# Listing tokens by expert: VectorE builds both one-hot rows, and an expert's two weights share a transfer

**Trace summary.** How to read it: one execution, slowest core, us unless ns; L and a number is a source line. 1 busy time by engine, 2 the same in 40 slices (tenths; PEclk the granted TensorE clock), 3 DMA queues, 4 the chain that set the end, 5 groups by cost and what they waited for, 6 DMA issues and landing times. The chain is left out here.

```text
span 4862.4 us, 92864 instructions
## 1 busy us (share of the span) xinstructions
PE 4269.3 (88%) x30824; PEld 3210.9 (66%) x30824; DVE 2234.9 (46%) x5679; ACT 1695.8 (35%) x3695; POOL 2147.2 (44%) x2596
## 2 busy tenths in 40 slices
PE   6999799965679999599979997999999995699991
PEld 5877566643158887489857774666666664588881
DVE  4554466467435543355545544555555556200002
ACT  2444255432013332233324443555555551121220
POOL 1110222124986665476544434666666661511104
PEclk9999899965579999799989998999999995799995
DMA  1000000000049999888800004333333321355553
GB/s 49 0 0 1 25 11 9 5 28 26 0 144 306 305 304 245 209 290 298 279 18 0 0 1 137 79 101 101 102 100 71 98 67 50 115 186 182 187 169 116
DMA packets 317744, 536.30 MB, mean 110 GB/s; under 512 B 38896, under 2 KB 159728, under 8 KB 306544
## 3 DMA queue, kind: packets, MB, share of 16 engines
q1 hardware_dynamic: 176880, 336.44, 20.6%
q0 software_dynamic: 107264, 136.38, 12.2%
q10 hardware_dynamic: 33408, 60.83, 3.3%
HBM read 376.23 MB, written 140.51 MB: 106 GB/s over the span
## 5 line engine op out<-in xcount | busy, mean ns | idle before, releaser
L1668 POOL DMA_INDIRECT L_ffn_xin<-zs,L_ffn_listed x464 | 454.6, 980 | 690.4 <-PE L_ffn_bank L1678 613.1
L1693 PE MATMUL L_ffn_bank<-L_ffn_xT,L_ffn_w 128*128 128x256 f32 x2816 | 658.5, 384 | 19.4 <-issue 11.4
L398 POOL TENSOR_TENSOR L_xattn_p<-L_xattn_p,L_xattn_rsum 128x1024 f32<-128x1024 f32 x256 | 484.7, 1893 | 272.8 <-DVE L_xattn_rsum L466 270.4
L1693 PEld LDWEIGHTS L_ffn_bank<-L_ffn_xT,L_ffn_w 128*128 128x128 f32 x2816 | 524.5, 193 | 84.5 <-issue 12.0
L1704 PE MATMUL L_ffn_bank<-L_ffn_w,L_ffn_hid 128*128 128x256 f32 x2048 | 484.0, 381 | 10.1 <-issue 10.0
L433 DVE TENSOR_REDUCE L_xattn_negmax<-L_xattn_scores 128x2 f32<-128x1024 f32 x256 | 313.1, 1223 | 380.1 <-PE L_xattn_scores L540 380.1
L1733 ACT ACTIVATE L_ffn_xT<-L_ffn_bank 128x512 f32<-128x512 f32 x232 | 138.5, 597 | 968.0 <-DVE L_ffn_yo L1854 649.9
L1704 PEld LDWEIGHTS L_ffn_bank<-L_ffn_w,L_ffn_hid 128*128 128x128 f32 x2048 | 391.1, 191 | 66.5 <-issue 12.5
L1916 POOL DMA_INDIRECT L_ffn_back<-ys,L_ffn_slots x320 | 317.4, 992 | 221.1 <-issue 72.5
L1854 DVE COPY L_ffn_yo<-L_ffn_bank 128x512 f32<-128x512 f32 x232 | 160.4, 691 | 547.9 <-PE L_ffn_bank L1704 540.7
L1003 ACT ACTIVATE L_attn_pT<-L_attn_bank 128x384 f32<-128x384 f32 x512 | 223.5, 488 | 379.5 <-PE L_attn_bank L1092 379.5
(11 more groups left out here) (310 smaller groups left out, 8955.6 us busy)
## 6 DMA issues: line engine op xcount, KB each, us to landing
L_ffn_w<-in_L_ffn_w SPq DMA_DIRECT2D x80, 1024.0 KB, 5.2
ys<-L_ffn_yo ACTq DMA_DIRECT2D x232, 256.0 KB, 4.7
L_ffn_w<-in_L_ffn_w SPq DMA_DIRECT2D x192, 256.0 KB, 5.0
kv<-kv_k_row SPq DMA_DIRECT2D x128, 256.0 KB, 3.7
kv<-kv_v_row SPq DMA_DIRECT2D x128, 256.0 KB, 3.7
L_xattn_mask<-in_L_xattn_mask POOLq DMA_DIRECT2D x256, 128.0 KB, 2.5
L_xattn_kT<-kv SPq DMA_DIRECT2D x16, 2048.0 KB, 9.9
L_xattn_v<-kv SPq DMA_DIRECT2D x16, 2048.0 KB, 15.4
```

The source lines that it names most:

```text
L398: pool.tensor_tensor(p[:, s % 4, :, :], p[:, s % 4, :, :], rsum[:, s % 2, :, None].to_broadcast([P, 2, c.keys]), ALU.mult).then_inc(n_read ...
L1668: pool.indirect_dma_start(xin[j % U][:, t, :], None, zs, bass.IndirectOffsetOnAxis(ap=listed[:, 2 * j + t:2 * j + t + 1], axis=0)).then_in ...
L1693: e = pe.matmul(out[:, u * RB:(u + 1) * RB], w1[c % U][:, cc, rows], xT[c % 2][:, cc, :], start=cc == 0, stop=cc == DC - 1)
```

**Starting point.**

| what | before |
|---|---|
| median of 3 runs | 4859.64 us |
| the profiled execution | 4864.15 us, span 4862.4 us |
| list of layer 0: first `hot_low` to the listing read from PSUM | 1186.67 to 1389.63 us |
| GpSimd, `hot_low`, mean of 320 | 801 ns |
| TensorE busy, 1200 to 1300 us (list) | 63.55 of 100 us, granted clock 0.50 |
| TensorE busy, 1450 to 1500 us (blocks of layer 0) | 50.00 of 50 us, granted clock 1.00 |
| DMA engines, 1450 to 1500 us | share 0.96, 295 GB/s |
| VectorE, a reduction over 128x1024 float32 (L433) | mean 1223 ns |

**Reference program.**

```python
# layer 0: 64 experts, 8 per token, hidden width 128, and a shared expert
g = jax.lax.ragged_dot(x_sorted, we_gate, group_sizes)
u = jax.lax.ragged_dot(x_sorted, we_up, group_sizes)
o = jax.lax.ragged_dot(jax.nn.silu(g) * u, we_down, group_sizes)
y = jnp.zeros_like(x_flat).at[tok].add(o * w_sorted[:, None])
...
# layer 1: 8 experts, 2 per token, hidden width 1024
h = jax.nn.relu(jnp.einsum('bsd,fd->bsf', x, w1[e]))
y = jnp.einsum('bsf,df->bsd', h, w2[e])
out = out + combine[..., e, None] * y
```

**Modification.** VectorE now makes `hot_low` for all choices of a tile (8 or 2) with one broadcast comparison, in two buffers by tile; the token's number is multiplied into `hot_high` instead. GpSimd takes no part in the list. In layer 0 the two weight matrices of an expert lie side by side in DRAM and in SBUF, and come in one transfer of 384 KB, issued when the block four earlier has finished its second matmuls. Layer 1 keeps its weight transfers.

```diff
-        hot_low = sb("hot_low", [P, RING, P], F16)
+        hot_low = sb("hot_low", [P, 2, K, P], F16)
...
+            w_all = [sb(f"w_{i}", [P, DC * W1 + NF * D]) for i in range(U)]
+            w1 = [w[:, 0:DC * W1].rearrange("p (c f) -> p c f", c=DC) for w in w_all]
+            w2 = [w[:, DC * W1:].rearrange("p (f d) -> p f d", d=D) for w in w_all]
...
+                def load_both(g, c):
+                    if exists(g, c):
+                        ex = expert(sp, g, c)
+                        sp.wait_ge(y_ready, number_of(g, c) + 1)
+                        sp.dma_start(w_all[c % U][:, :], ins["w"][bass.ds(ex, 1), :, :].rearrange("e p f -> p (e f)")).then_inc(w1_in[c % U], 16)
...
                 def body(g, c):
-                    load_w1(g, c + U + 1)
-                    load_w2(g, c + U)
+                    if moe0:
+                        load_both(g, c + U)
+                    else:
+                        load_w1(g, c + U + 1)
+                        load_w2(g, c + U)
...
             def _(pool):
-                pool.wait_ge(spots_ready, 1)
-                for i, (tile, k) in enumerate(picks):
-                    if i >= RING:
-                        pool.wait_ge(added, i - RING + 1)
-                    pool.tensor_scalar(hot_low[:, i % RING, :], iota[:, 0:P], low_f[:, tile, k:k + 1], token[:, tile:tile + 1], ALU.is_equal, ALU.mult).then_inc(low_made, 1)
...
-                for i in range(LISTED):
-                    pe.wait_ge(low_made, i + 1)
+                for i, (tile, k) in enumerate(picks):
+                    pe.wait_ge(low_made, tile + 1)
                     pe.wait_ge(high_made, i + 1)
-                    pe.matmul(list_ps[:, 0:NH], hot_low[:, i % RING, :], hot_high[:, i % RING, :], start=i == 0, stop=i == LISTED - 1).then_inc(added, 1)
+                    pe.matmul(list_ps[:, 0:NH], hot_low[:, tile % 2, k, :], hot_high[:, i % RING, :], start=i == 0, stop=i == LISTED - 1).then_inc(added, 1)
...
                 for i, (tile, k) in enumerate(picks):
+                    if k == 0:
+                        if tile >= 2:
+                            dve.wait_ge(added, (tile - 1) * K)
+                        dve.tensor_tensor(hot_low[:, tile % 2, :, :], iota[:, None, 0:P].to_broadcast([P, K, P]), low_f[:, tile, :, None].to_broadcast([P, K, P]), ALU.is_equal).then_inc(low_made, 1)
                     if i >= RING:
                         dve.wait_ge(added, i - RING + 1)
-                    dve.tensor_scalar(hot_high[:, i % RING, :], iota[:, 0:NH], high_f[:, tile, k:k + 1], None, ALU.is_equal).then_inc(high_made, 1)
+                    dve.tensor_scalar(hot_high[:, i % RING, :], iota[:, 0:NH], high_f[:, tile, k:k + 1], token[:, tile:tile + 1], ALU.is_equal, ALU.mult).then_inc(high_made, 1)
```

More of the change, by code:

```diff
@@ L1571, in expert_phase @@
         owner_taken = sem("p_owner_taken")
-        spots_ready = sem("p_spots_ready")
         low_made = sem("p_low_made")
@@ L1577, in expert_phase @@
         e_done = sem("p_e_done")
-        w1 = [sb(f"w1_{i}", [P, DC, W1]) for i in range(U)]
-        w2 = [sb(f"w2_{i}", [P, NF, D]) for i in range(U)]
+        if moe0:
[3 more added lines that the diff above has]
+        else:
+            w1 = [sb(f"w1_{i}", [P, DC, W1]) for i in range(U)]
+            w2 = [sb(f"w2_{i}", [P, NF, D]) for i in range(U)]
         xin = [sb(f"xin{i}", [P, TT, D]) for i in range(U)]
@@ L1643, in load_w2 @@
                         sp.dma_start(w2[c % U][:, :, :], ins["w2"][bass.ds(ex, 1), :, :].rearrange("e p (f d) -> p (e f) d", d=D)).then_inc(w2_in[c % U], 16)
+                def load_both(g, c):
[3 more added lines that the diff above has]
+                        sp.dma_start(w_all[c % U][:, :], ins["w"][bass.ds(ex, 1), :, :].rearrange("e p f -> p (e f)")).then_inc(w1_in[c % U], 16)
                 sp.wait_ge(owner_taken, 1)
                 for c in range(U):
-                    load_w1(0, c)
-                    load_w2(0, c)
-                load_w1(0, U)
-                def body(g, c):
-                    load_w1(g, c + U + 1)
-                    load_w2(g, c + U)
+                    if moe0:
+                        load_both(0, c)
+                    else:
+                        load_w1(0, c)
+                        load_w2(0, c)
+                if not moe0:
+                    load_w1(0, U)
+                def body(g, c):
+                    if moe0:
+                        load_both(g, c + U)
+                    else:
+                        load_w1(g, c + U + 1)
+                        load_w2(g, c + U)
                 over_blocks(sp, body)
@@ L1699, in down @@
                         pe.wait_ge(hid_ready, HID0 + j * HP + HP)
-                        pe.wait_ge(w2_in[c % U], round_of(g, c) * 16 + 16)
+                        if not moe0:
+                            pe.wait_ge(w2_in[c % U], round_of(g, c) * 16 + 16)
                         pe.wait_ge(yo_ready, j + 1)
@@ L1805, in _ @@
                 dve.tensor_tensor(high[:, :, :], high[:, :, :], odd[:, :, :], ALU.bitwise_or)
-                dve.tensor_copy(low_f[:, :, :], low[:, :, :]).then_inc(spots_ready, 1)
+                dve.tensor_copy(low_f[:, :, :], low[:, :, :])
                 dve.drain()
@@ L2062, in layout @@
         "L0_ffn_br": np.broadcast_to(g["L0_ffn_b_router"], (P, 64)),
-        "L0_ffn_w1": chunked(gate_up), "L0_ffn_w2": chunked(g["L0_ffn_we_down"]),
+        "L0_ffn_w": np.concatenate([chunked(gate_up), chunked(g["L0_ffn_we_down"])], axis=2),
         "L0_ffn_ws1": by_rows(shared_gate_up), "L0_ffn_ws2": g["L0_ffn_ws_down"],
```

**After the run.** Run time went down by 2.3%.

The changed kernel took 4748.44 us (median of 9 runs) against 4858.53 us (median of 10 runs of the kernel before): the ratio is 0.9774, 95% interval 0.9763 to 0.9784, so 2.3% faster. One of the nine runs took 7207.97 us at a mean granted clock of 0.552, where the other eight took 4740.78 to 4753.47 us at 0.920 to 0.928; it is a slow run, and the ratio compares fast runs alone. The profiled execution took 4754.78 us, its span is 4753.1 us, 109.3 us less than the span before.

What follows compares the result with a forecast made beforehand. The prediction took the list, paced by GpSimd, to bound the kernel while it is made, and TensorE the blocks. 4859.6 - 85 - 22 + 5 = 4758 us, 8 times in 10 between 4715 and 4805.

Steps and rivals of the forecast that it cites:

- The list of layer 0: Making layer 0's list, 256 pairs in 32 tiles: from 203 us to about 118 us, 85 us saved.
- 0.27 us for a row of `hot_high`: VectorE's rows in the list: ten in 2.67 us, 0.27 each, with the second operation expected to cost nothing.
- 1.3 us for the comparison of a whole tile: VectorE making eight `hot_low` at once, 1024 elements a partition: taken as 1.3 us, between estimates of 1.36 and 1.22.
- an allowance for TensorE: Layer 0's list: 0.50 us matmuls back to back would make 128 us, partly overlapping fill, so 118 rather than 110.
- The list of layer 1: Making layer 1's list, 64 pairs, 51 us: a tile of two at some 0.9 us, 29 us in all, 22 saved.
- The joined weight transfer: Weight loads in the blocks: fewer transfers gain nothing; joined landing in 9.4 us instead would end near 4920 us.
- 5 us allowed for stalls: Blocks of layer 0: weights are requested later and arrive in time by a small margin, so 5 us is added.
- The reason given: Blocks: TensorE is the bound, 3.03 us a block and busy throughout, so fewer transfers gain nothing.
- the landing of 384 KB: Joined weight load in the blocks: lands in 5.6 us, needed 5.9 us after issue.
- The sum: Whole kernel: 4859.6 less 85 and 22 for the lists, plus 5 for stalls, gives 4758 us.

**Why the prediction was right, and which of its terms were off.**

**The main cause.** The kernel was faster because the rows of `hot_low`, which set the pace of a list that every block has to wait for, moved from GpSimd to VectorE. GpSimd took 0.80 us for a row; VectorE ran the very same instruction in 0.22 us. With that move, with no batch and no moved multiplication, the kernel took 4746.99 us against 4856.56, a ratio of 0.978 (0.9759 to 0.98; the whole change: 0.9774). That kernel kept the joined weight transfer, which gave nothing by itself, and the room for two tiles of `hot_low`, which could not have helped GpSimd: it was busy without a pause before. In layer 0 the list fell from 203.0 us to 116.3 us by the move and to 111.5 us by the whole change; in layer 1 the whole change took it from 50.0 to 24.7 us. The Trainium skill, "GPSIMD Engine Reference", Engine selection, names VectorE for elementwise work on a tile, and calls GpSimd about twice as slow with two input tensors but roughly line-rate with one. For rows of 128 elements the traces bear out the choice and not the last part: the same instruction with one input tensor took 0.80 us there and 0.22 us on VectorE, a factor of 3.6, and the measurement decides.

**The list of layer 0: predicted 118 us, 85 us saved; measured 111.5 and 91.5.** The prediction took VectorE for the bound, with 3.45 us for a tile of eight choices, and the tile took 3.46. That this agrees so well was luck: two terms behind it were off and cancelled. It counted 0.27 us for a row of `hot_high` and expected the multiplication, which became the second operation of this row, to cost nothing. That step failed: the rows start 0.29 us apart, and 0.23 us apart in the kernel that leaves the multiplication out, so the multiplication costs 16 us of list. The 0.27 us had been read from rows with one operation that VectorE made while GpSimd ran beside it. And the prediction took 1.3 us for the comparison of a whole tile, where 1.15 us was measured. What made 118 us of the 110 us that VectorE's work came to was an allowance for TensorE, priced at 0.50 us a matmul back to back. That was too dear: eight matmuls took 2.72 us, of which the last one's length is 0.52, so they start 0.31 us apart, and in each tile TensorE waited 0.73 us for VectorE.

**The list of layer 1: predicted 29 us, 22 us saved; measured 24.7 and 25.3.** The mechanism held, as VectorE was busy for 27.22 of the 28 us from 4042 to 4070 us; a tile of two took 0.76 us and not 0.9.

**The joined weight transfer: predicted to gain nothing, 5 us allowed for stalls.** No gain was right: with the joined transfer alone the ratio was 1.0008 (0.9999 to 1.0017). The reason given, that TensorE is busy throughout the blocks, holds for their first 500 us only: in the last 135 us before the return TensorE was busy for 98.42 us in the kernel before, and a weight load of 256 KB issued there took 15.3 us (median) to land, against 5.0 over the whole stage. The stalls came and were small. Over 490 us of the even first part TensorE was never idle in three kernels with two transfers (the kernel before, the new list alone, the multiplication alone moved), and idle for 7.0 us in the changed kernel and for 1.5 to 2.1 us in three others with the joined transfer (that transfer alone, and the two that make `hot_low` on VectorE row by row). The prediction put the landing of 384 KB at 5.6 us against 5.9 us until it is needed, and the median was 5.2 us; the changed kernel's waits for weights in that part were 0.9 us at the longest, 3.6 us in all. What this adds to the kernel's time is not shown: from the first gather to the first return gather 638.0 to 638.4 us passed in those three, 638.1 us with the new list alone and 639.1 us with the multiplication alone moved, but 644.8 us in the trace of the kernel before and 648.6 us in that of the changed kernel.

**What in the change was not needed.** Eight choices at once are worth 5 us of list: single comparisons on VectorE start 0.16 us apart, 1.30 us for eight, against 1.15 us for the batch. The Trainium skill, "VectorE: DVE Perf Modes", the perf-mode tier table, gives an operation on two tensors one element a cycle in float32, and one on a bfloat16 tensor and a scalar four. The trace agrees in direction: the batch of 1024 elements, whose two inputs are float16 and float32, runs at 0.9 elements per ns, and a row of 384 in float16, 16 bits too, with a scalar operand every 0.23 us is 1.7 elements per ns. That fits a batch that saves the fixed part of seven instructions and loses most of it to a slower form, but no run parts the two. Taking the multiplication out of GpSimd's row would also have helped by itself, to 0.61 us a row and a list of 153.6 us (one run, 4782.87 us), but it is no part of the gain once the row has moved: on VectorE, row by row, the list takes 116.8 us with the multiplication in `hot_high` and 116.3 us with it in `hot_low`.

**The sum.** Predicted 4758 us, measured 4748.44: 110 us less than before, where 102 had been forecast. The lists saved 117 us in the traces where 107 had been forecast. The rest of the span took 7.5 us more, 3.8 in the blocks of layer 0 and 3.7 elsewhere, which is near the 5 us set aside for stalls but not shown to be the transfer's: with the new list and two transfers the kernel also gained 111 us (4743.16 against 4854.2) where its two lists had fallen by 117.

**What to carry to other kernels.**

Where one engine's rows gate a stretch in which the others only wait, price the same instruction on the engine that has time to spare first; the engine mattered here far more than the batching. When work moves to an engine, add up what that engine then does per step, second operations included, and take its price from rows in which nothing runs beside it. A stage's length in one trace against one trace moves by several us from execution to execution; a part of a change that is worth less than that needs a run by itself, or a count that does not mix with the rest, such as an engine's idle time in an even stretch.

**What the runs showed of the hardware that was not expected.**

- A multiplication as the second operation of a comparison has a price on both engines: on GpSimd a row of 128 went from 0.61 to 0.80 us, on VectorE from 0.16 to 0.22 us, and a row of 384 on VectorE from 0.23 to 0.29 us.
- A row of `hot_high` with both operations had a median of 451 ns where rows stood 0.60 us apart and GpSimd worked without a pause (the kernel before with the multiplication moved), and 383 ns where rows followed one another and GpSimd was idle (the changed kernel). The sharing is not the whole of it: at the start of the first kernel's list, where rows followed one another beside GpSimd, they took 370 to 427 ns.
- From 1190 to 1270 us, inside the list, the granted clock was 0.50, the 1.2 GHz level, in the changed kernel with TensorE busy for 63.07 us, and 1.00, the 2.4 GHz level, without the multiplication, with TensorE busy for 52.35 us. What lifted it is not shown. The list was VectorE's either way, busy for all of the 80 us: eight matmuls at the higher clock took 1.93 us of a tile of 2.97, at the lower 2.72 of 3.46.
